# Eleven of the last stage's 32 output tiles computed within the slots of the last scan chunk

## What was changed

Slots 1 to 4 of the last chunk now hold four of the 16 FFN blocks each. Slots 5 to 15 each compute one tile of the last stage, tokens 0 to 1407: the FFN matmuls after state 8, tanh and silu on ScalarE after the decay of state 11, the output projection after state 11, VectorE's product after states 14 and 15, and GpSimd's addition of x in the next slot. The last stage keeps the other 21 tiles. Buffers are laid elsewhere for it (the LN buffers hold the FFN matrices, `uc[:, 0]` the output weights from slot 0 on), and the slots of the third chunk get other offsets (`LATE`).

```diff
-LATE = (0, 0, 3, 3, 1, 3, 3, 1, 0, 3, 1, 3, 3, 1, 3, 0)
-MJ = (1, 2, 3, 4, 5, 6, 7, 8)
+LATE = ((0,) * 9 + (3, 1) + (0,) * 5,
+        (0, 0, 3, 3, 1, 3, 3, 1, 0, 3, 1, 3, 3, 1, 3, 0))
+MJ = (1, 2, 3, 4)
+OJ = tuple(range(5, 16))
+NO = len(OJ)
...
-        b = LATE[j] if front else 0
+        b = LATE[c < NCH - 2][j] if front else 0
...
-            for m in range(2):
-                yield "m", 2 * (j - 1) + m
+            for m in range(4):
+                yield "m", 4 * (j - 1) + m
+        elif j in OJ:
+            yield "f", OJ.index(j)
+            yield "s", OJ.index(j)
...
-        xb = sb("xb", [128, 2, D], F32)
-        ln_tm = sb("ln_tm", [128, 2, D])
-        lnf = sb("lnf", [128, 2, NK, 128])
+        lnr = sb("lnr", [128, NK * D])
+        xb = lnr[:, 0:4 * D].bitcast(F32).rearrange("p (n d) -> p n d", n=2)
+        ln_tm = lnr[:, 4 * D:6 * D].rearrange("p (n d) -> p n d", n=2)
+        lnf = lnr[:, 6 * D:8 * D].rearrange("p (n k t) -> p n k t", n=2, k=NK)
...
-        uc0 = uc[:, 0]
-        w3 = uc0[:, 0:NK, :]
-        vv = uc0[:, NK:NJ, :]
-        wout = uc0
-        mm = xh.rearrange("p a k c -> p (a k c)").rearrange(
+
+
+        w3 = lnr.rearrange("p (k n) -> p k n", k=NK)
+        mm = w3
+        vv = xh.rearrange("p a k c -> p (a k c)").rearrange(
             "p (k n) -> p k n", k=NK)
+        wout = uc[:, 0]
+        xns = [cdg[:], szo.rearrange("p a (k t) -> p (a k) t", k=4)]
+        ybs = win.rearrange("p n a k m -> p n (a k) m")
+        gts = zf.rearrange("p a t -> p (a t)")
+        xos = wst
...
+            def load_os(o):
+                if o == 0:
+                    filled(h, 1, "m", 2 * NK - 1)
+                    h.wait_ge(d_yb, 16 * (NCH - 1) * NJ)
+                    for p in range(2):
+                        h.wait_ge(d_szs[p], 16 * NQ)
+                    h.wait_ge(a_wz, 30 + 40)
+                if o >= 2:
+                    filled(h, 1, "s", o - 2)
+                h.dma_start(out=xns[o % 2].rearrange("p k t -> p (k t)"),
+                            in_=xn_sp[:, o, :]).then_inc(d_xno, 16)
+                h.dma_start(out=ybs[:, o % 2].rearrange("p j t -> p (j t)"),
+                            in_=yb_sp[:, o].rearrange("p j t -> p (j t)")
+                            ).then_inc(d_ybs, 16)
+
+            def load_xos(o):
+                if o:
+                    h.wait_ge(d_outs, 16 * o)
+                h.dma_start(out=xos[:], in_=x_tm[
+                    o * 128:(o + 1) * 128, :]).then_inc(d_xos, 16)
+
+            def store_os(o):
+                h.wait_ge(g_xs, o + 1)
+                h.dma_start(out=out_tm[o * 128:(o + 1) * 128, :],
+                            in_=xos[:]).then_inc(d_outs, 16)
+                if o + 1 < NO:
+                    load_xos(o + 1)
...
-                        h.wait_ge(p_ud, (NCH - 1) * NJ)
                         h.wait_ge(d_wzs, 16 * 40)
+                        h.wait_ge(d_xhs, 16 * (NT - TT))
+                        h.wait_ge(d_xns[0], 16 * TT // 2)
+                        h.wait_ge(d_xns[1], 16 * (NT - TT // 2))
...
+                        h.wait_ge(p_ud, (NCH - 1) * NJ)
+                        for k in range(NJ):
+                            h.dma_start(out=wout[:, k, :],
+                                        in_=wz_sp[24 + k]).then_inc(d_wo, 16)
                     if j in MJ:
-                        for m in range(2 * (j - 1), 2 * j):
+                        for m in range(4 * (j - 1), 4 * j):
                             if m + 2 < 2 * NK:
                                 filled(h, 1, "m", m)
                                 h.dma_start(out=win[:, m % 2, 0].rearrange(
                                     "p k m -> p (k m)"),
                                     in_=wz_sp[NK + m + 2]).then_inc(
                                         d_wt[m % 2], 16)
-                    if j == 9:
-                        filled(h, 0, "m", 2 * NK - 1)
-                        filled(h, 1, "m", 2 * NK - 1)
-                        for k in range(NJ):
-                            h.dma_start(out=wout[:, k, :],
-                                        in_=wz_sp[24 + k]).then_inc(d_wo, 16)
+                    if j in OJ:
+                        load_os(OJ.index(j))
+                        if j == OJ[0]:
+                            load_xos(0)
+                    if j - 1 in OJ:
+                        store_os(OJ.index(j - 1))
             store_y(NQ - 1)
+            store_os(NO - 1)
...
+            def product(o, p):
+                filled(h, p, "s", o)
+                h.wait_ge(a_sis, o + 1)
+                g = gts[:, p * HT:(p + 1) * HT]
+                h.tensor_tensor(g, bank(p, "s", o), g, ALU.mult).then_inc(
+                    b_sem(e_b, p, "s", o), 1)
...
+                    if c == NCH - 1 and j in OJ and s in (14, 15):
+                        product(OJ.index(j), s - 14)
...
+            def ffn_out(o):
+                if o:
+                    h.wait_ge(g_xs, o)
+                for p in range(2):
+                    filled(h, p, "f", o)
+                    h.activation(gts[:, p * HT:(p + 1) * HT],
+                                 bank(p, "f", o), AF.Tanh).then_inc(
+                                     b_sem(e_b, p, "f", o), 1)
+                for p in range(2):
+                    read_out(h, p, "f", o)
+                h.activation(gts, gts, AF.Silu).then_inc(a_sis, 1)
...
-                    if c == NCH - 1 and j in MJ and s in (8, 14):
-                        ffn_w_out(2 * (j - 1) + (s - 8) // 6)
-
-            for o in range(NT):
+                    if c == NCH - 1 and j - 1 in MJ and s == 1:
+                        ffn_w_out(4 * (j - 1) - 1)
+                    if c == NCH - 1 and j in MJ and s in (8, 11, 14):
+                        ffn_w_out(4 * (j - 1) + (s - 8) // 3)
+                    if c == NCH - 1 and j in OJ and s == 11:
+                        ffn_out(OJ.index(j))
+
+            for o in range(NT - NO):
...
+            def ffn_tile(o):
+                if o == 0:
+                    h.wait_ge(d_fb, 16)
+                    for p in range(2):
+                        read_out(h, p, "m", 2 * NK - 1)
+                h.wait_ge(d_xno, 16 * (o + 1))
+                for p in range(2):
+                    fill(p, "f", o)
+                    for k in range(NK):
+                        h.matmul(bank(p, "f", o), xns[o % 2][:, k, :],
+                                 mm[:, k, p * HT:(p + 1) * HT],
+                                 start=(k == 0), stop=False)
+                    h.matmul(bank(p, "f", o), one3[:],
+                             fb3[:, p * HT:(p + 1) * HT], start=False,
+                             stop=True).then_inc(b_sem(p_b, p, "f", o), 1)
+
+            def out_tile(o):
+                if o == 0:
+                    h.wait_ge(d_wo, 16 * NJ)
+                h.wait_ge(d_ybs, 16 * (o + 1))
+                for p in range(2):
+                    fill(p, "s", o)
+                    for k in range(NJ):
+                        h.matmul(bank(p, "s", o), ybs[:, o % 2, k, :],
+                                 wout[:, k, p * HT:(p + 1) * HT],
+                                 start=(k == 0), stop=False)
+                    for k in range(4):
+                        x = h.matmul(
+                            bank(p, "s", o)[:, k * 128:(k + 1) * 128],
+                            xns[o % 2][:, 4 * p + k, :], idb[:], start=False,
+                            stop=(k == 3))
+                    x.then_inc(b_sem(p_b, p, "s", o), 1)
...
-                    if c == NCH - 1 and j in MJ and s in (4, 10):
-                        ffn_w(2 * (j - 1) + (s - 4) // 6)
+                    if c == NCH - 1 and j in MJ and s in (4, 7, 10, 13):
+                        ffn_w(4 * (j - 1) + (s - 4) // 3)
+                    if c == NCH - 1 and j in OJ and s == 8:
+                        ffn_tile(OJ.index(j))
+                    if c == NCH - 1 and j in OJ and s == 11:
+                        out_tile(OJ.index(j))
...
+            def add_x(o):
+                for p in range(2):
+                    read_out(h, p, "s", o)
+                h.wait_ge(d_xos, 16 * (o + 1))
+                h.tensor_tensor(xos[:], xos[:], gts, ALU.add).then_inc(
+                    g_xs, 1)
...
+                    if c == NCH - 1 and k == 3 and j - 1 in OJ:
+                        add_x(OJ.index(j - 1))
                 if q + 1 < NQ:
                     w_mul(q + 1)
-
-            for o in range(NT):
+            add_x(NO - 1)
```

More of the change, by code:

```diff
@@ L319, in build_program @@
         d_out = sems("d_out", 4)
+        d_xno, d_ybs, d_xos, d_outs = (sem(n) for n in (
+            "d_xno", "d_ybs", "d_xos", "d_outs"))
+        a_sis, v_ts, g_xs = sem("a_sis"), sem("v_ts"), sem("g_xs")
         p_f, a_th, a_si, p_s, v_t, g_x = (sem(n) for n in (
@@ L569, in _ @@
                         filled(h, 1, "v", NQ - 1)
+                        filled(h, 1, "z", NQ - 1)
                         h.wait_ge(d_fbs, 16)
```

(34 more changed lines are left out.)

## What the kernel has to compute

```python
xn = layernorm(x)
r  = layernorm(xn) * gamma + beta
u, z = split(r @ in_proj_w)              # 1024 -> 2 x 2048
u  = silu(depthwise_conv4(u) + conv_b)
B  = (u @ x_proj_w)[:, 16:]              # 16 states
delta = softplus(u @ dt_proj_w + dt_b)   # 2048 -> 2048
for t:  h = h * exp(delta[t] * A) + u[t] * delta[t] * B[t]
        y[t] = h.sum(over the 16 states)
s  = ((y + u * D) * silu(z)) @ out_proj_w + xn
g  = silu(tanh(xn @ W0 @ W1 @ W2 + bias))
out = x + s * g
```

## The kernel as it stood

| | before |
|---|---|
| time, median of 3 runs | 3358.03 us (3357.85 to 3510.22) |
| the profiled execution's time / its span | 3355.82 us / 3354.3 us |
| cores, span | 3341.6 to 3354.3 us |
| granted TensorE clock, cores | 0.850 to 0.852 |
| busy share of PE, DVE, ACT, POOL | 73%, 78%, 65%, 71% |
| chain that ended last: PE, DVE, issue, ACT, POOL | 32%, 27%, 20%, 12%, 5% |
| largest line in that chain | DVE scan, L761, 23% |

### One profiled run, no edit

How to read it: one execution, slowest core, us unless ns; L and a number is a source line. 1 busy time by engine, 2 the same in 40 slices (tenths; PEclk the granted TensorE clock), 3 DMA queues, 4 the chain that set the end, 5 groups by cost and what they waited for, 6 DMA issues and landing times.

```text
span 3354.3 us, 37298 instructions; the slowest of 8 cores (3341.6 to 3354.3 us)
## 1 busy us (share of the span) xinstructions
PE 2457.3 (73%) x9860; PEld 970.1 (29%) x10048; DVE 2602.0 (78%) x1439; ACT 2177.6 (65%) x2807; POOL 2388.9 (71%) x760
## 2 busy tenths in 40 slices
PE   5995776767777777767777777776677755579999
PEld 3442222322222222222222222222122211124444
DVE  4327888798889988988889998999999999941111
ACT  5555887778777777778777777777566655521111
POOL 9307788777878787877688887887999989931221
PEclk9997888978887888888888889898778866679999
DMA  6864322222231111122332222222211120035554
GB/s 193 243 192 135 101 82 88 70 75 85 85 136 60 63 57 63 63 76 95 111 125 98 88 90 84 88 91 94 96 40 49 38 76 26 19 117 159 154 154 129
DMA packets 179220, 325.92 MB, mean 97 GB/s; under 512 B 79551, under 2 KB 96319, under 8 KB 173896
## 3 DMA queue, kind: packets, MB, share of 16 engines
q1 hardware_dynamic: 179016, 323.53, 30.3%
HBM read 226.87 MB, written 96.61 MB: 96 GB/s over the span
## 4 chain that ended last, share of the span: by engine, by line
PE 32%; DVE 27%; issue 20%; ACT 12%; POOL 5%; DMA 2%; DVEq 1%; ACTq 0%; SPq 0%; POOLq 0%
DVE hb L761 23%; PE psf L1328 7%; PE psf L1134 6%; PE psf L1188 6%; POOL pbf L1383 4%; PE psf L1152 4%; PE psf L1314 3%; ACT psf L980 3%; PE psf L1197 3%; DVE yb L743 2%; DVE dl L734 1%; ACT L980 1%; ACT sp L940 1%; ACT uc L901 1%; ACT lnf L814 1%
## 5 line engine op out<-in xcount | busy, mean ns | idle before, releaser
L1383 POOL TENSOR_TENSOR pbf<-wu,brep 128x2048 bf16<-128x2048 bf16 x512 | 2072.3, 4063 | 263.8 <-DVE hb L761 250.2
L761 DVE TENSOR_TENSOR_SCAN hb<-psf,hst,pbf 128x1024 bf16<-128x1024 f32 x768 | 1740.6, 2329 | 136.8 <-ACT psf L980 109.2
L980 ACT ACTIVATE psf<-dl,aneg 128x1024 f32<-128x1024 f32 x1024 | 1139.2, 1115 | 617.1 <-DVE hb L761 605.1
L1197 PE MATMUL psf<-hb,idb 128*128 128x512 bf16 x1956 | 672.8, 445 | 582.6 <-DVE hb L761 576.1
L761 DVE TENSOR_TENSOR_SCAN hb<-psf,pbf 128x1024 bf16<-128x1024 f32 x256 | 567.1, 2272 | 93.0 <-ACT psf L980 62.2
L1134 PE MATMUL psf<-xh,win 128*128 128x512 bf16 x2048 | 553.3, 428 | 15.6 <-ACT lnf L814 9.0
L1188 PE MATMUL psf<-uc,wdt 128*128 128x512 bf16 x2023 | 534.3, 424 | 20.2 <-ACT wdt L997 18.1
L1197 PEld LDWEIGHTS psf<-hb,idb 128*128 128x128 bf16 x2048 | 179.4, 102 | 988.3 <-issue 876.7
L1370 POOL TENSOR_TENSOR wu<-dl,uc 128x1024 bf16<-128x1024 f32 x64 | 136.0, 2125 | 371.6 <-DVE dl L734 371.6
L1188 PEld LDWEIGHTS psf<-uc,wdt 128*128 128x128 bf16 x2048 | 222.2, 109 | 332.6 <-issue 147.2
L1134 PEld LDWEIGHTS psf<-xh,win 128*128 128x128 bf16 x2048 | 220.1, 109 | 336.4 <-issue 156.6
(11 more groups left out here) (82 smaller groups left out, 1758.9 us busy)
## 6 DMA issues: line engine op xcount, KB each, us to landing
win<-win_sp SPq DMA_DIRECT2D x48, 512.0 KB, 3.7
wdt<-wdt_sp SPq DMA_DIRECT2D x48, 512.0 KB, 3.6
wst<-wz_t SPq DMA_DIRECT2D x40, 512.0 KB, 4.7
sz_sp<-szo SPq DMA_DIRECT2D x128, 128.0 KB, 1.9
brep<-b_sp SPq DMA_DIRECT2D x16, 1024.0 KB, 10.2
szr<-sz_sp SPq DMA_DIRECT2D x64, 256.0 KB, 3.2
yb_sp<-yb SPq DMA_DIRECT2D x64, 256.0 KB, 2.8
brep<-yb_sp SPq DMA_DIRECT2D x32, 512.0 KB, 6.2
```

What stands on the lines that cost most here:

```text
L761: h.tensor_tensor_scan(hb[:, m % 8, :], dab[m % 2], pbf[:, m // 2 % 3, s % 2, :], 0.0 if c == 0 else hst[:, j, s:s + 1], ALU.mult, ALU.add ...
L980: h.activation(dab[m % 2], dl[:, q % 2, :], AF.Exp, scale=aneg[:, q % NJ, s:s + 1]).then_inc(a_da, 1)
L1197: x = h.matmul(yps[:, p * HT:(p + 1) * HT], idb[:], hb[:, m % 8, p * HT:(p + 1) * HT], start=False, stop=(s == S - 1))
L1383: h.tensor_tensor(pbf[:, m // 2 % 3], wu[:, q % 2, None, :].broadcast_to([128, 2, TS]), brep[:, 2 * k:2 * k + 2, :], ALU.mult).then_inc(g_ ...
```

## Expected

VectorE was taken to bound the last chunk and TensorE the last stage; 3358 us before, minus 127 for eleven tiles, plus 55 for longer slots, gave 3286 us, range 3256 to 3316.

## On the chip

Change in run time: -2.3%.

The kernel after takes 3282.24 us (median; 3279.66 us the lowest), the kernel before 3361.15 us beside it: a ratio of 0.9771 with a 95% interval of [0.9759, 0.9784], so 2.3% faster.

A forecast was written before the change was run, and what follows sets the result against it.

The forecast's parts named there:

- The saving: Last stage, TensorE bounds: eleven tiles fewer at 11.5 us each take 127 us off the end.
- the cost: Slots 5 to 15 of the last chunk: each grows by about 5 us, 11 slots by 55 us.
- the two products on VectorE: Slots 5 to 15: two products of 0.69 us moved into each slot cost VectorE 1.4 us.
- ScalarE's block: Slots 5 to 15: two tanh, a silu and two table loads, 4.8 us, make scans wait, taken as 3.6 us.
- with a little for the tanh waiting on its matmuls: Slots 5 to 15: small allowance for tanh waiting on FFN matmuls, within the 3.6 us, above 3.4 us from front slots.
- TensorE and GpSimd have room: Moved slots: 58 more matmuls, 11.6 us, fit TensorE's idle 43 us in four slots; GpSimd's addition fits the longer slot.
- A slot, read as 37.5 us: Last chunk before the change: VectorE bounds, 150 us of 150 busy, 18 of 72 instructions a slot.
- The case named as slower: Moved slots: TensorE at low clock holds VectorE up, slot 53 us, 15 longer, kernel 3396 us; slower given chance 0.03.
- Weight products packed, at no price: Last chunk: packed weight products change little, since VectorE had no gap with two of them a slot.
- The third chunk's offsets, nothing plus or minus 10 us: Third chunk: its new slot offsets were put at no change in time, plus or minus 10 us.

## Review

### Why the prediction was right

The forecast was 3286 us, from 3358 - 127 + 55; the time is 3282 us, and the range of 3256 to 3316 us holds it. The saving was right for the reason given. That the cost came so close was luck: two of its terms were wrong in opposite directions.

**The main cause: a tile costs 11.5 us where TensorE bounds and about 5 us where VectorE bounds.** Eleven tiles went from the one place to the other. The last stage shrank from 388.8 to 261.8 us, and slots 5 to 15 of the last chunk grew from 418.6 to 476.1 us (medians of the cores): -127.0 + 57.5 = -69.5 us, of a change of some 76 us in all; 5.9 us more came from the third chunk. With only four tiles moved and everything else as in the kernel after, the time was 3329.2 us, so each of the other seven was worth 6.7 us.

**The saving, 127 us.** It was read as 11 times TensorE's 11.5 us a tile in the last stage. Measured: 127.0 us. It holds because TensorE was busy nearly all the time there (99.5 of 100 us), so a stage with fewer tiles is shorter by whole tiles.

**The cost, 55 us: the sum was right, but two of its terms were not.** The prediction took 1.4 us a slot for the two products on VectorE, and 3.6 us of waiting for ScalarE's block of two table loads, two tanh and a silu, which holds up the decay that VectorE's scan needs: 3.4 us by likeness to a silu block in the front slots (those of the first three chunks), "with a little for the tanh waiting on its matmuls". Measured were 57.5 us, 5.2 a slot, made up otherwise: 1.15 us for the products, some 2 us for the block, some 2 us for the matmuls. With TensorE's FFN matmuls put two states earlier, so that ScalarE never waits for them, VectorE's gaps fell from 44.1 to 22.0 us (the kernel to 3260.4 us). So waiting for the matmuls was half of the gap of 4.0 us a slot and not a little, and the block by itself costs 1.9 us (2.9 in the last slot) and not 3.4. The products cost less than their 1.4 us because the next scan starts 0.58 us after nearly each of them has started, while it still runs (0.67 us).

The 3.4 us was all of VectorE's waiting for ScalarE's decay, 95.6 us, divided by 28 front slots. Gap by gap in the trace of the kernel before, only 56.4 us of it, 2.0 us a slot, stood ahead of a scan whose decay came behind a table load; 12.3 us that the trace puts down to TensorE stood behind the same blocks, which makes 2.5 us a slot at most. The other 39.2 us had no table load in ScalarE's work since the scan before last: 16.9 us of them stood ahead of scan 5 in six slots in which ScalarE itself waited for matmuls, as in the second and third of these lines (start us, length us, in brackets the idle time before):

```profile
1195.79 2.35 DVE L761 TENSOR_TENSOR_SCAN hb<-psf,hst,pbf 128x1024 bf16<-128x1024 f32 x1 [3.06 <-ACT psf L980]
...
1553.31 0.69 ACT L920 ACTIVATE dl<-psf,prm 128x512 f32<-128x512 f32 x1 [2.54 <-PE psf L1188]
...
1556.12 2.35 DVE L761 TENSOR_TENSOR_SCAN hb<-psf,hst,pbf 128x1024 bf16<-128x1024 f32 x1 [3.25 <-ACT psf L980]
...
1750.59 1.20 DVE L734 TENSOR_TENSOR dl<-dl,sp 128x1024 f32<-128x1024 f32 x1
1754.08 2.35 DVE L761 TENSOR_TENSOR_SCAN hb<-psf,hst,pbf 128x1024 bf16<-128x1024 f32 x1 [2.30 <-ACT psf L980]
```

So the front slot's block was a fair likeness, and its price was read too high. What VectorE does beside the block counts too: in the last line it had just done the next slot's delta (1.20 us), as in the moved slots, and waited 2.30 us; in the first, at the border of two slots and without delta, 3.06 us. The 2.9 us of the last slot of all, which has no delta, fits that.

**Table loads.** With tanh and silu replaced by a function of the same length that needs no load, and the matmuls early, no gap is left in slots 5 to 15, VectorE is busy in 431.0 of 431.2 us, and the kernel takes 3237.5 us. So of the 57.5 us that the slots grew, 12.7 are the products, and the other 44.8 are the late matmuls and the table loads, about half each (22.2 and 22.6 us, or 24.9 and 19.9 with the loads taken away first); two functions of the length of tanh and one of the length of silu (2.3 us) fit into ScalarE's idle time. The Trainium skill, "ScalarE: Activation LUTs", section "What ACT_TABLE_LOAD costs", gives about 1283 ns for a load, and the loads here take 1283 ns. It adds about 1380 ns of drain to every switch to a different set of functions; the timeline shows none: a silu ends at 2784.80 us, the load runs from 2784.82 to 2786.10 and the next instruction starts at 2786.11. The measurement decides.

**TensorE and GpSimd have room.** Right in what was summed: the kernel with early matmuls and no table loads kept every matmul and every addition in the slots, and VectorE alone bounded them. The working did not show it: 43 us idle in four slots are 10.7 us a slot, less than the 11.6 us set against them. But those four slots held weight products; slots 5 to 15, of which only four did, had 14.8 us idle each on average (256.2 of 418.6 us busy), and TensorE's busy time there rose by 8.2 us a slot, to 346.7 us in all. (A slot, read as 37.5 us, takes 38.1, 418.6 / 11; the sum does not use it.) The case named as slower, TensorE at the low clock holding VectorE up by 15 us a slot, did not come true at that size: the granted clock in slots 5 to 15 is 0.82 (0.70 before), between the two levels of 0.5 and 1.0. A part of it was there. TensorE stood idle for 121.6 us between its sums over the states, and the FFN matmuls behind state 8 began at the low level, with weight loads 0.43 us apart for the first six to ten of the 18, and 0.22 us after that. By an estimate from the profile's rows this is enough for the 1.9 us a slot of waiting: 0.22 us apart, 18 would take 4 us, and ScalarE came to its second tanh 4.8 us after the first weight load at the earliest. No run changed the clock alone. The Trainium skill, "TensorE: Matmul & The Clock Gate", section "Wait — 56ns, not 53.3ns?", gives 426.7 and 215.7 ns from start to start for 512 columns at the two levels, and the trace agrees with both to the two digits that it shows.

**Weight products packed, at no price.** Right: slots 1 to 4 take 152.7 us before and after, without a gap of VectorE, and TensorE's clock there rose from 0.81 to 0.95.

**The third chunk's offsets, nothing plus or minus 10 us.** They were worth 5.9 us by the stage, and with the old offsets put back alone the kernel took 3290.2 us, 8 us more (6 us by the ratios, whose intervals overlap). Inside what was allowed for.

### What to carry to other kernels

Price a piece of work by the engine that bounds the stage it leaves and the one that bounds the stage it enters: a tile of 11.5 us on TensorE cost about 5 us among VectorE's scans. Where an in-order engine feeds the bounding one only a step ahead, price the whole chain up to the moved work, including when its input is ready, and not its busy time: an earlier place for the matmuls, one number in the program, gave another 22 us. A likeness to another block in the same kernel is good for a first figure, but take only the gaps that belong to that block, and look at what else hides or delays it: here a block priced at 3.4 us cost 1.9, a wait priced at 0.2 us cost 2, and the two errors cancelled.

### What the runs showed of the hardware

- In the moved slots ScalarE's wait for the first half of the FFN matmuls (the last of them is L1327) stands ahead of the table load and not between the load and the tanh: "ACT_TABLE_LOAD x10 | 12.8, 1283 | 14.6 <-PE psf L1327 14.6". Whether a load placed by itself ahead of the wait would run in that time was not tried.
- The same work took a different time from slot to slot, in a fixed round of three: VectorE's one gap a slot, ahead of scan 12, was 4.4, 3.1 and 4.0 us, over and over, from slot 8 to slot 14 on every core, as the FFN matmuls passed from 0.43 to 0.22 us apart earlier or later (on the profiled core their last weight load came 6.7, 5.4 and 6.3 us after the first). With the matmuls two states earlier this still varied, from 5.4 to 6.8 us, and the gap did not: it was 1.91 us in each of ten slots.
